# Expert stage: the later blocks' codes are gathered and used later, and each block's rows of y are scattered five rounds later

### What does this kernel compute?

```python
xf = x.reshape(T, D)                                  # T = 2048 tokens, D = 256
gate_scores = softmax(xf @ gate_w)
topk_scores, topk_idx = top_k(gate_scores, 2)
topk_scores = topk_scores / sum(topk_scores)
h = gelu(einsum('td,edf->etf', xf, w1) + b1)          # F = 1024, 8 experts
y = einsum('etf,efd->etd', h, w2) + b2
y_sel = y[topk_idx.T, arange(T)]
out = einsum('kt,ktd->td', topk_scores.T, y_sel)
x = layernorm(x + out)
```

### What does the change do?

Three constants are altered, and no instruction is added or taken away. The gather of the further blocks' codes moves from the step of block 1, quarter 0 (round 4) to that of block 1, quarter 2 (round 6). The casts, transposes and index lists move from block 1, quarter 3 (round 7) to block 2, quarter 3 (round 11). The scatter of block j moves from round 4j + 7 to round 4j + 12.

```diff
-CODES_AT = (1, 3)
+CODES_AT = (2, 3)
...
 def f_steps():
-    return in_rounds([(NQ * j + q, 0, "BLK", (j, q), 5 if q == NQ - 1 else 4) for j in range(NBK) for q in range(NQ)])
+    return in_rounds([(NQ * j + q, 0, "BLK", (j, q), (0, 1, 2, 3, 9) if q == NQ - 1 else 4) for j in range(NBK) for q in range(NQ)])
...
-                    if (j, q) == (1, 0):
+                    if (j, q) == (1, 2):
                         pool.wait_ge(s_frow, 1)
                         for i in range(2):
                             pool.wait_ge(w_codes[i], 16 * 4 * (B // 2))
```

### What does the profiler show before the change?

One profiled execution on the slowest core, in us unless ns is written; L12 is line 12 of the kernel. 1 busy time (PEld: TensorE's weight loads), 2 busy tenths in 40 slices (PEclk: granted clock), 3 DMA queues, 4 the chain that ended last, 5 costly groups with the idle time before them and its releaser, 6 DMA issues.

```text
span 1408.1 us, 23661 instructions
## 1 busy us (share of the span) xinstructions
PE 1282.2 (91%) x9073; PEld 1094.1 (78%) x9073; DVE 909.7 (65%) x2305; ACT 577.7 (41%) x1172; POOL 731.3 (52%) x697
## 2 busy tenths in 40 slices
PE   6997899999999999999999999998873799999970
PEld 6997788888888888886677777776753799999970
DVE  4656722552272254224688898898875699999966
ACT  3566411121121112113455545553533477777732
POOL 3543566576576666644312232543435348888832
PEclk9998999999999999999999999998895899999995
DMA  6101233343442323321443336344644565666605
GB/s 185 41 12 46 61 103 92 98 120 90 123 132 90 105 75 108 102 66 40 126 126 97 98 90 122 61 137 128 203 91 156 149 212 220 225 232 238 232 24 165
DMA packets 63104, 169.56 MB, mean 120 GB/s; under 512 B 11029, under 2 KB 30735, under 8 KB 55056
## 3 DMA queue, kind: packets, MB, share of 16 engines
q1 hardware_dynamic: 52432, 122.19, 30.1%
q0 software_dynamic: 10560, 45.86, 9.1%
HBM read 138.57 MB, written 33.38 MB: 122 GB/s over the span
## 4 chain that ended last, share of the span: by engine, by line
PE 74%; DVE 13%; POOL 3%; DMA 3%; issue 3%; ACT 2%; SPq 1%; another core or an unknown queue 0%; ACTq 0%; POOLq 0%; DVEq 0%
PE bank L458 16%; PE bank L460 15%; PE bank L459 15%; PE bank L1348 9%; PE bank L466 6%; PE bank L1186 3%; PE bank L1105 3%; DVE shiftE L1871 2%; DVE shiftE L1865 2%; PE bank L1173 2%; PE bank L1264 1%; PE bank L1199 1%; DVE x_tok L2031 1%; PE bank L1241 1%; DMA slot_codes<-codes,slot 1%
## 5 line engine op out<-in xcount | busy, mean ns | idle before, releaser
L1731 DVE CAST hid_hi<-bank 128x512 fp32r<-128x512 f32 x96 | 66.4, 692 | 253.6 <-ACT bank L1463 252.5
L600 POOL TENSOR_TENSOR wpiece_lo<-wraw,wpiece_hi 128x1024 fp32r<-128x1024 f32 x88 | 212.0, 2409 | 7.3
L458 PE MATMUL bank<-hid_hi,wpiece_lo 128*128 128x512 f32 x512 | 201.9, 394 | 0.0
L460 PE MATMUL bank<-hid_hi,wpiece_hi 128*128 128x512 f32 x512 | 200.8, 392 | 0.0
L459 PE MATMUL bank<-hid_lo,wpiece_hi 128*128 128x512 f32 x512 | 198.7, 388 | 0.0
L598 POOL TENSOR_SCALAR wpiece_hi<-wraw 128x1024 fp32r<-128x1024 f32 x88 | 93.9, 1067 | 153.2 <-PE bank L460 127.2
L1463 ACT ACTIVATE bank<-bank,ffn_scales 128x512 f32<-128x512 f32 x64 | 42.4, 662 | 303.6 <-PE bank L460 303.6
L460 PEld LDWEIGHTS bank<-hid_hi,wpiece_hi 128*128 128x128 f32 x512 | 96.1, 188 | 22.4
L459 PEld LDWEIGHTS bank<-hid_lo,wpiece_hi 128*128 128x128 f32 x512 | 96.1, 188 | 21.4
L458 PEld LDWEIGHTS bank<-hid_hi,wpiece_lo 128*128 128x128 f32 x512 | 96.2, 188 | 19.9 <-DVE hid_lo L1733 0.8
L1612 ACT ACTIVATE bank<-bank,w1raw 128x256 f32<-128x256 f32 x184 | 74.7, 445 | 82.9 <-PE bank L460 82.9
(11 more groups left out here) (342 smaller groups left out, 3570.3 us busy)
## 6 DMA issues: line engine op xcount, KB each, us to landing
wraw<-in_C_w SPq DMA_DIRECT2D x88, 512.0 KB, 3.6
w2raw<-in_F_w SPq DMA_DIRECT2D x8, 1152.0 KB, 8.7
w1raw<-in_F_w SPq DMA_DIRECT2D x8, 1028.0 KB, 6.9
split_qk<-qk_hi SPq DMA_DIRECT2D x64, 128.0 KB, 2.7
xt_lo<-split_qk SPq DMA_DIRECT2D x8, 1024.0 KB, 4.9
xt_hi<-split_qk SPq DMA_DIRECT2D x8, 1024.0 KB, 5.0
split_qk<-qk_lo SPq DMA_DIRECT2D x32, 128.0 KB
split_qk<-ctx_raw SPq DMA_DIRECT2D x32, 128.0 KB, 3.1
```

The costliest lines, as they stand in the source:

```text
L458: pe.e.matmul(o, sl, mh, start=start and i == 0, stop=False)
L460: made = pe.e.matmul(o, sh, mh, start=False, stop=stop and i == n - 1)
L600: pool.e.tensor_tensor(pair[1], raw, f(pair[0]), ALU.subtract).then_inc(done, 1)
```

### How fast was the old version?

| | |
|---|---|
| median of 3 runs | 1411.38 us (1410.02 to 1412.32) |
| the profiled execution | 1409.86 us, span 1408.1 us |
| TensorE busy | 1282.2 us (91%) |
| VectorE busy | 909.7 us (65%) |
| ScalarE busy | 577.7 us (41%) |
| GpSimd busy | 731.3 us (52%) |
| mean granted TensorE clock | 0.954 |

### Faster or slower?

Run time went up by 0.81%.

The changed kernel takes 1422.11 us (median of 10 runs, 1418.21 to 1423.97) where the kernel before takes 1409.81 us in the runs beside it: 1.0081 times as long, with a 95% interval of 1.0068 to 1.0094. It is slower by some 12 us; 1403.0 was forecast. (The ratio is measured with its interval and is not exactly the quotient of the medians.) The profiled execution of the changed kernel took 1426.06 us.

What follows compares the result with a forecast made beforehand. TensorE was taken to set the time, busy 46 of 46 us. Taking off 6.5 us of wait and most of 2.4 us of clock loss, some 8.5 us together, with scatters at nothing, gave 1403.0 us, range 1400.5 to 1406.5.

Steps and rivals of the forecast that it cites:

- The later scatters I count as nothing: Scatters of y moved later: no time cost, since TensorE shows no idle time in the steady stretch.
- close behind: Steady stretch: VectorE busy 45.19 of 46 us, ranked just after TensorE, busy 46 of 46 and setting the time.
- The wait at the codes: TensorE's 9.3 us hold before the row-code transposes: DMA wait vanishes, some 2.8 us remain, taking off 6.5 us.
- VectorE's lag: At the codes, casts stand behind VectorE's work of the round before, so some 2.8 of 9.34 us remain.
- A hole of 2.8 us probably leaves the clock high: After the shortened TensorE wait at the codes, most of 2.4 us lost to slow matmuls is regained.
- the codes part: Later gather and use of the codes: shorter TensorE wait (6.5 us) and most of 2.4 us clock loss, some 8.5 together.
- The rival that was named: Block 4's weight loads come too late, moving hole and clock fall there; about 1411 us, no separate chance given.

### Why was the prediction wrong?

**The measured outcome and its cause.** The change made the kernel 12.3 us slower (1422.1 against 1409.8 us; ratio 1.0081, 1.0068 to 1.0094). Moving each block's scatter of y from the fourth to the first of a block's four rounds moved GpSimd's splits of w2 (L759, weights into high and low parts) in time, so that they hold up VectorE's own splits (L1933 of w1, L1935 of w2) for 2.55 us a block in place of 1.40. VectorE had no slack, so from block 5 on a block takes some 12.8 us and not 11.64, and TensorE waits for VectorE in each. That costs 19 us (15.75 between blocks 2 and 18; 3.4 behind them, where a wait of 2.1 us for VectorE was also followed by 3.4 us at half the clock), and the shorter wait of TensorE for the row codes gives 7 us back. With the scatters alone moved the kernel took 1430.4 us; with the codes alone moved, 1406.1 us; with both, but the scatter in the fourth round as before (four rounds later, not five), 1406.5 us.

**"The later scatters I count as nothing" is the step that failed.** The term put at nothing measured some 19 us. It was argued from TensorE, which showed no idle time in the steady stretch of the kernel before. That reading holds, but it looks at one engine only. VectorE was busy 45.19 of 46 us there, and "close behind" was in truth level: it was idle 0.14 us a block (128.38 of 130 us busy), and it is idle just as little in the changed kernel, where TensorE waits for it (128.58 of 130). Of the 11.64 us of a block 1.40 us went to splits that were held up, and some 10.2 (the rest) to all else. Where an engine has no slack, what makes its instructions longer makes the block longer: 1.15 us more of held-up time, 1.15 us more of period. The clue stood in the trace of the kernel before: VectorE's L1935 took from 0.41 to 0.97 us at one shape, the long ones beside GpSimd's splits. With GpSimd's splits cut to 16 of 256 columns in the changed kernel, VectorE's busy time fell from 128.6 to 116.6 us in 130 and the kernel took 1404.9 us.

The Trainium skill states this coupling: in "SBUF — State Buffer", section "Who interferes with whom", a VectorE instruction with two SBUF inputs contends with a GpSimd instruction that reads SBUF, and the port pair that they share is an exclusive lock. The traces agree: of the instructions that every block repeats, only VectorE's with two SBUF inputs stretch (0.42 to 2.10 us), while those with an input in PSUM keep 0.68 to 0.69. The section also says that the order of issue decides who blocks. The records of the changed kernel, taken as they stand, say otherwise: VectorE's split, recorded from 1230.97 us, was held up through two of GpSimd's, recorded from 1231.32. Its own predecessor ended only at 1231.05, and GpSimd's spans are rough, so the order at the port is not settled by the records.

**The wait at the codes**, where TensorE stands still before it transposes the row codes, was forecast nearly right: the wait for the DMA would go, and VectorE's lag of some 2.8 us would stay. TensorE waited 3.1 us there, 9.3 before. The two times that were subtracted for the lag (1106.4 and 1103.9 us) give only 2.5; the 0.54 us from the first cast to the first transpose belong to it too, and with them it is 3.0.

**"A hole of 2.8 us probably leaves the clock high" failed too** (the hole is TensorE's wait at the codes), at a cost of some 1.5 us: of the 3.4 us from 1123.0 to 1126.4 us, in which matmuls of 256 columns came every 0.21 us in place of 0.115, 3.4 x (1 - 0.115/0.21) = 1.5 were lost. These rows of the changed kernel's timeline show the end of the hole and the rise of the clock:

```profile
1122.64 0.22 PE L466 MATMUL bank<-ident,first_codes_f 8*128 8x8 f32 x1 [3.09 <-DVE more_codes_f L1948]
...
1126.14 0.41 PE L1348 MATMUL bank<-w_hi,gh_hi 128*128 128x256 f32 x1
1126.35 0.32 PE L1348 MATMUL bank<-w_hi,gh_lo 128*128 128x256 f32 x1
1126.52 0.28 PE L1348 MATMUL bank<-w_lo,gh_hi 128*128 128x256 f32 x1
```

So the codes part gained 6.95 us, 6.2 of it the shorter wait, where 8.5 was counted.

**The rival that was named**, that the weights of block 4 would be loaded too late once TensorE got there sooner, did not come up: between the additions of blocks 2 and 4 the changed kernel took 22.94 us, the one before 22.62, and TensorE's waits in the changed kernel name no weights.

**What stays open.** That the scatter's round sets the time is shown by moving it alone, and that the splits are what collides by shrinking them. Which split loses is read from the timelines alone; no run moved a split by itself. In three traces (the changed kernel, the scatters alone moved, and the scatters four rounds later) VectorE's split of w2 had started 0.35 us before GpSimd's run of splits behind the scatters in 29 blocks, and took 2.08 to 2.10 us beside two of them and 2.77 to 2.79 beside three. Where the split of w1 was under way instead, neither took more than 1.3 us. One of the 29 blocks had the scatter in its old place, in the fourth round; why the two engines met otherwise there is not known. The scatter was tried in the fourth and the first round of a block only.

### What carries over to other kernels?

Before an instruction of GpSimd is moved because nobody waits for it, look at what VectorE does beside it: if VectorE's instructions with two SBUF inputs show different durations at one shape, the place of GpSimd's work is part of VectorE's time. Then add up the second-busiest engine's period with that stretch in it; here an engine that was busy for 98% of the period had no slack, though the chain of waits named another. And when one change moves two things, time each alone: here one part alone gained 5 us and the other alone cost 20.

### What did the runs show of the hardware?

- A GpSimd tensor_tensor on 128x256 floats can hold a VectorE tensor_tensor of the same size, 0.42 us by itself, for 2.10 us: VectorE waited through two of GpSimd's in a row (1.45 us), and in another run through three (2.12 us), for which it took 2.77. GpSimd's indirect DMA instructions went on as before once the splits were small, and the time for which VectorE's splits were held up was then 0.03 to 0.07 us a block.
- TensorE's granted clock was at 1.2 GHz (0.5 of full) after TensorE had waited for 3.1 us, and stayed there for 3.4 us of matmuls in the changed kernel; in the run with the scatters four rounds later, after a wait of the same length, the low stretch was 6.8 us. After one of 9.3 us, in the kernel before, it was 5.3 us of matmuls. A wait of 2.1 us in the changed kernel was followed by 3.4 us at 1.2 GHz as well, from 1.2 us after its end. The waits of up to 1.3 us, one in every block, left the clock at 2.4 GHz (1.00 from 1126.4 to 1351.7 us).
- In the kernel before, matmuls of 256 columns came every 0.21 us at the lower clock and every 0.115 us at the higher. The Trainium skill's "TensorE: Matmul & The Clock Gate", in Part 1 on the clock gate, has the columns divided by 1.2 GHz cold, and divided by 2.4 GHz with 2.5 ns added warm; an estimate from it for 256 columns is 0.213 and 0.109 us. The trace agrees at the lower clock and is 0.006 us longer at the higher.
